# Sixteen gather buffers, eight result buffers and gathers ten units ahead in the expert stage of a fused attention and expert kernel

### What does this kernel compute?

```python
logits = sigmoid(einsum('bth,eh->bte', X, Wr))
topk_vals, topk_I = top_k(logits.transpose(0, 2, 1), k)            # k = 128 rows of each sequence
Xg = take_along_axis(X, idx_flat[:, :, None], axis=1).reshape(B, E, k, H)
Q, K, V = split(einsum('beki,eij->bekj', Xg, Wqkv), 3, axis=-1)    # Q and K then get a rotary turn
scores = where(topk_I[..., :, None] >= topk_I[..., None, :], Q @ K.T / sqrt(HP), -inf)
AV = einsum('bekm,bemd->bekd', softmax(scores), V) * topk_vals[..., None]
Xpre = einsum('bekj,eji->beki', AV, Wo)
out = zeros((B, T, H)).at[arange(B)[:, None], idx_flat].add(Xpre.reshape(B, E * k, H))
```

### What does the change do?

The buffers for gathered rows go from 8 to 16 and those for results from 4 to 8. To have room for 16, three tiles of the first stage (`trig`, `frac_abs`, `bound`) become slices of one tile `wide`, over which `xg` is laid; `xp` moves to the tile `retr`. GpSimd issues the gather of unit n + 10 before the scatter of unit n - 3. The expert rounds of TensorE and VectorE are 16 units long instead of 8, with ends of 21 and 19 unrolled steps; ScalarE keeps its rounds of 8.

```diff
+        wide = sb("wide", [P, 12 * HALF])
+        trig = wide[:, 0:8 * HALF].rearrange("p (s c n t) -> p s c n t", s=2, c=2, n=2)
+        frac_abs = wide[:, 8 * HALF:10 * HALF].rearrange("p (n t) -> p n t", n=2)
+        bound = wide[:, 10 * HALF:12 * HALF].rearrange("p (n t) -> p n t", n=2)
...
-        xg = trig_flat[:, 0:8 * GROW].rearrange("p (s w) -> p s w", s=8)
-        xp = trig_flat[:, 8 * GROW:8 * GROW + 4 * D].rearrange("p (s w) -> p s w", s=4)
+        xg = wide[:, 0:16 * GROW].rearrange("p (s w) -> p s w", s=16)
+        xp = retr[:, :, :, :].rearrange("p h c t -> p (h c t)").rearrange("p (s w) -> p s w", s=8)
...
+        def run_expert_rounds(eng, step):
+
+            for i in range(-5, 16):
+                step(i // 16, i % 16, i)
+            with eng.Fori(1, E - 1) as k:
+                for m in range(16):
+                    step(k, m, None)
+            for i in range(EXPERT_UNITS - 16, EXPERT_UNITS + 3):
+                step(i // 16, i % 16, i)
...
-                n = 8 * k + m
+                n = 16 * k + m
...
-                    wait(dve, scattered[u], 16 * (2 * k + (m - 3) // 4))
+                    wait(dve, scattered[(m - 3) % 8], 16 * (2 * k + (m - 3) // 8))
...
-            for n in range(-5, EXPERT_UNITS + 3):
-                ahead, behind = n + 5, n - 3
+            for n in range(-10, EXPERT_UNITS + 3):
+                ahead, behind = n + 10, n - 3
                 if ahead < EXPERT_UNITS:
-                    wait(pool, rope_done, ahead - 7)
+                    wait(pool, rope_done, ahead - 15)
                     nc.gpsimd.indirect_dma_start(
-                        out=xg[:, ahead % 8, :], out_offset=None, in_=xn_rows,
+                        out=xg[:, ahead % 16, :], out_offset=None, in_=xn_rows,
...
                 if behind >= 0:
                     pool.wait_ge(xp_done, behind + 1)
```

More of the change, by code:

```diff
@@ L122, in build @@
         frac = sb("frac", [P, 2, 2, HALF])
-        frac_abs = sb("frac_abs", [P, 2, HALF])
-        trig = sb("trig", [P, 2, 2, 2, HALF])
-        bound = sb("bound", [P, 2, HALF])
+        wide = sb("wide", [P, 12 * HALF])
+        trig = wide[:, 0:8 * HALF].rearrange("p (s c n t) -> p s c n t", s=2, c=2, n=2)
+        frac_abs = wide[:, 8 * HALF:10 * HALF].rearrange("p (n t) -> p n t", n=2)
+        bound = wide[:, 10 * HALF:12 * HALF].rearrange("p (n t) -> p n t", n=2)
         retr = sb("retr", [P, 2, FC, HALF])
@@ L151, in build @@
         w_fo = x_flat[:, 0:E * D].rearrange("p (e d) -> p e d", e=E)
-        trig_flat = trig[:, :, :, :, :].rearrange("p s c n t -> p (s c n t)")
         tanh_flat = tanhs[:, :, :, :].rearrange("p s n t -> p (s n t)")
-        xg = trig_flat[:, 0:8 * GROW].rearrange("p (s w) -> p s w", s=8)
-        xp = trig_flat[:, 8 * GROW:8 * GROW + 4 * D].rearrange("p (s w) -> p s w", s=4)
+        xg = wide[:, 0:16 * GROW].rearrange("p (s w) -> p s w", s=16)
+        xp = retr[:, :, :, :].rearrange("p h c t -> p (h c t)").rearrange("p (s w) -> p s w", s=8)
         xg_split = w_split[:, 0, :, :, :].rearrange("p c h d -> p (c h d)").rearrange(
@@ L211, in build @@
             "wr_col_done")]
-        gathered = [sem(f"gathered{i}") for i in range(8)]
-        scattered = [sem(f"scattered{i}") for i in range(4)]
+        gathered = [sem(f"gathered{i}") for i in range(16)]
+        scattered = [sem(f"scattered{i}") for i in range(8)]
         (xg_mm, xg_hi_done, xg_lo_done, wx_hi_done, wx_lo_done, qkv_mm,
@@ L451, in expert_step @@
             def expert_step(k, m, i):
-                n = 8 * k + m
+                n = 16 * k + m
                 if has(i, 0, EXPERT_UNITS):
-                    if m == 0:
-                        wait(pe, wx_lo_done, k + 2 if i is None else min(k + 2, 2 * E))
+                    if m % 8 == 0:
+                        wait(pe, wx_lo_done, 2 * k + m // 8 + 2 if i is None else min(2 * k + m // 8 + 2, 2 * E))
                     wait(pe, qkv_done, n)
@@ L458, in expert_step @@
                         wait(pe, xg_lo_done, n + 1)
-                    row = k // 2 % 2 * 2
+                    row = k % 2 * 2
                     for g, (xpart, wp) in enumerate(((1, 0), (0, 1), (0, 0))):
@@ L478, in expert_step @@
                     pe.matmul(ps[6 + (m - 3) % 2][:, 0:D], av_t[:, (m - 3) % 2, :],
-                              w_fo[:, (k + (m - 3) // 8) // 2, :], start=True, stop=True).then_inc(xp_mm, 1)
+                              w_fo[:, k + (m - 3) // 16, :], start=True, stop=True).then_inc(xp_mm, 1)
                 if has(i, -2, EXPERT_UNITS - 2):
-                    g = (m + 2) % 8
+                    g = (m + 2) % 16
                     wait(pe, xg_lo_done, n + 2)
-                    pe.wait_ge(gathered[g], 16 * (k + (m + 2) // 8) + 16)
+                    pe.wait_ge(gathered[g], 16 * (k + (m + 2) // 16) + 16)
                     for c in range(2):
@@ L496, in expert_step @@
                               start=True, stop=True).then_inc(av_mm, 1)
-            run_expert_steps(pe, expert_step)
+            run_expert_rounds(pe, expert_step)
         @block.scalar
@@ L896, in expert_step @@
                                             ).then_inc(xg_lo_done, 1)
-                if m == 3 and has(i, 0, EXPERT_UNITS - 16):
-                    split_lo(k + 2)
+                if m % 8 == 3 and has(i, 0, EXPERT_UNITS - 16):
+                    split_lo(2 * k + m // 8 + 2)
                 if has_out:
@@ L901, in expert_step @@
                     nc.vector.reciprocal(row_scale[:, u % 2:u % 2 + 1], denom[:, :]).then_inc(scale_done, 1)
-                    wait(dve, scattered[u], 16 * (2 * k + (m - 3) // 4))
+                    wait(dve, scattered[(m - 3) % 8], 16 * (2 * k + (m - 3) // 8))
                     wait(dve, xp_mm, n - 2)
                     wait(dve, scale_done, n - 2)
-                    nc.vector.tensor_scalar(xp[:, u, :], ps[6 + u % 2][:, 0:D], row_scale[:, u % 2:u % 2 + 1], None,
+                    nc.vector.tensor_scalar(xp[:, (m - 3) % 8, :], ps[6 + u % 2][:, 0:D], row_scale[:, u % 2:u % 2 + 1], None,
                                             ALU.mult).then_inc(xp_done, 1)
-            run_expert_steps(dve, expert_step)
+            run_expert_rounds(dve, expert_step)
         @block.gpsimd
@@ L993, in _ @@
             pool.wait_ge(ids_done, 1)
-            for n in range(-5, EXPERT_UNITS + 3):
-                ahead, behind = n + 5, n - 3
+            for n in range(-10, EXPERT_UNITS + 3):
+                ahead, behind = n + 10, n - 3
                 if ahead < EXPERT_UNITS:
-                    wait(pool, rope_done, ahead - 7)
+                    wait(pool, rope_done, ahead - 15)
                     nc.gpsimd.indirect_dma_start(
-                        out=xg[:, ahead % 8, :], out_offset=None, in_=xn_rows,
+                        out=xg[:, ahead % 16, :], out_offset=None, in_=xn_rows,
                         in_offset=bass.IndirectOffsetOnAxis(ap=row_ids[:, ahead:ahead + 1].bitcast(U32), axis=0)
-                    ).then_inc(gathered[ahead % 8], 16)
+                    ).then_inc(gathered[ahead % 16], 16)
                 if behind >= 0:
@@ L1007, in _ @@
                             ap=row_ids[:, behind:behind + 1].bitcast(U32), axis=0),
-                        in_=xp[:, behind % 4, :], in_offset=None, compute_op=ALU.add).then_inc(scattered[behind % 4], 16)
-            for g in range(4):
-                pool.wait_ge(scattered[g], 16 * EXPERT_UNITS // 4)
+                        in_=xp[:, behind % 8, :], in_offset=None, compute_op=ALU.add).then_inc(scattered[behind % 8], 16)
+            for g in range(8):
+                pool.wait_ge(scattered[g], 16 * EXPERT_UNITS // 8)
 def rope_rows():
```

### What does the profiler show before the change?

How to read it: one execution, slowest core, us unless ns; L and a number is a source line. 1 busy time by engine, 2 the same in 40 slices (tenths; PEclk the granted TensorE clock), 3 DMA queues, 4 the chain that set the end, 5 groups by cost and what they waited for, 6 DMA issues and landing times. The chain is left out here.

```text
span 1041.3 us, 17792 instructions
## 1 busy us (share of the span) xinstructions
PE 868.1 (83%) x4670; PEld 700.3 (67%) x4670; DVE 883.7 (85%) x2334; ACT 701.9 (67%) x1595; POOL 763.2 (73%) x748
## 2 busy tenths in 40 slices
PE   6899999999999999999974019888888888888884
PEld 4567777777777777777753019777777777777773
DVE  5699999999999999999988968877777777777774
ACT  4889998999999989999850006555555555555552
POOL 2378888888888888888771025888888888888885
PEclk8999999999999999999976559999999999999998
DMA  9567777877767877865461414555555555555554
GB/s 310 162 178 180 174 158 171 199 199 170 183 147 180 203 170 179 199 121 110 84 143 21 141 42 77 97 99 97 96 97 97 99 96 98 99 97 96 97 97 58
DMA packets 80743, 138.35 MB, mean 133 GB/s; under 512 B 23849, under 2 KB 61250, under 8 KB 80450
## 3 DMA queue, kind: packets, MB, share of 16 engines
q0 software_dynamic: 35840, 73.42, 42.8%
q1 hardware_dynamic: 43234, 62.94, 18.6%
q10 hardware_dynamic: 1632, 1.57, 0.5%
HBM read 69.75 MB, written 91.23 MB: 155 GB/s over the span
## 5 line engine op out<-in xcount | busy, mean ns | idle before, releaser
L1005 POOL DMA_INDIRECT out_x<-trig,row_ids x128 | 203.6, 1591 | 46.3 <-issue 37.8
L353 PE MATMUL kq_banks<-xn_split,w_split 128*128 128x512 f32 x768 | 196.0, 404 | 3.6 <-DVE frac L748 3.6
L999 POOL DMA_INDIRECT trig<-xn_rows,row_ids x128 | 129.1, 1009 | 77.7 <-DVE row_ids L832 38.9
L462 PE MATMUL kq_banks<-xn_split,w_split 128*128 (+1 forms) x768 | 168.2, 354 | 0.2 <-ACT sq_area L609 0.2
L353 PEld LDWEIGHTS kq_banks<-xn_split,w_split 128*128 128x128 f32 x768 | 140.8, 190 | 33.5 <-issue 4.6
L387 PE MATMUL proj_banks<-wo_c,retr 128*128 128x257 f32 x512 | 144.0, 408 | 19.5 <-DVE row_area L688 19.5
L756 DVE TENSOR_TENSOR_SCAN w_nat<-bank,bound 128x1024 f32<-128x1024 bf16 x64 | 146.1, 2283 | 0.4 <-POOL w_nat L945 0.4
L368 PE MATMUL bank<-xn_split,w_split 128*128 128x512 f32 x384 | 106.1, 411 | 29.1 <-DVE bound L718 29.1
L462 PEld LDWEIGHTS kq_banks<-xn_split,w_split 128*128 128x128 f32 x768 | 129.8, 190 | 0.6 <-ACT sq_area L609 0.6
L615 ACT ACTIVATE w_split<-kq_banks 128x256 fp32r<-128x256 f32 x128 | 49.0, 383 | 113.4 <-PE kq_banks L485 113.4
L368 PEld LDWEIGHTS bank<-xn_split,w_split 128*128 128x128 f32 x384 | 67.2, 188 | 73.1 <-DVE bound L718 61.6
(11 more groups left out here) (130 smaller groups left out, 2188.4 us busy)
## 6 DMA issues: line engine op xcount, KB each, us to landing
out_x<-row_area POOLq DMA_DIRECT2D x64, 512.0 KB, 6.2
x_sb<-in_L_attn_x SPq DMA_DIRECT2D x32, 512.0 KB, 3.6
xn_rows<-row_area SPq DMA_DIRECT2D x32, 512.0 KB, 3.4
xn_rows<-rope_rows SPq DMA_DIRECT2D x16, 384.0 KB, 11.2
row_area<-in_L_ffn_Wqkv SPq DMA_DIRECT2D x8, 384.0 KB, 6.0
trig<-xn_rows,row_ids POOLq DMA_INDIRECT x128, 3.0
out_x<-trig,row_ids POOLq DMA_INDIRECT x128
logit_rows<-lg_sb SPq DMA_DIRECT2D x64, 16.0 KB
```

What stands on the lines that cost most here:

```text
L353: mm = pe.matmul(bank[:, :], w_split[:, n, c, wp, f * P:(f + 1) * P], part[:, j, c, :], start=(g + c == 0), stop=(g + c == 3))
L462: mm = pe.matmul(ps[1][:, 0:QW], xg_split[:, m % 2, xpart, c * P:(c + 1) * P], w_cur[:, row + c, wp, :], start=(g + c == 0), stop=(g + c = ...
L999: nc.gpsimd.indirect_dma_start(out=xg[:, ahead % 8, :], out_offset=None, in_=xn_rows, in_offset=bass.IndirectOffsetOnAxis(ap=row_ids[:, ah ...
L1005: nc.gpsimd.indirect_dma_start(out=out_rows, out_offset=bass.IndirectOffsetOnAxis(ap=row_ids[:, behind:behind + 1].bitcast(U32), axis=0), ...
```

### How fast was the old version?

| what | value |
|---|---|
| median of 3 runs (lowest, highest) | 1043.75 us (1041.84, 1043.8) |
| the profiled execution: its time, its span | 1043.02 us, 1041.3 us |
| mean granted TensorE clock | 0.954 |
| VectorE busy over the span | 883.7 us (85%) |
| TensorE matmul busy over the span | 868.1 us (83%) |
| GpSimd busy over the span | 763.2 us (73%) |
| window 634 to 1016 us: GpSimd, TensorE, VectorE busy | 309.7, 334.9, 300.2 us of 382 |
| chain of waits, share of GpSimd's two indirect DMA lines | 18% and 11% |

### What happened to the run time?

New time over old: 0.9924, so faster.

The kernel with the change takes 1035.39 us, the median of 6 runs (1034.41 to 1036.41), against 1043.78 us before (1041.59 to 1044.96). The ratio is 0.9924 with a 95% interval of 0.9912 to 0.9936: some 8 us less, between 6.7 and 9.2. The profiled execution took 1036.41 us with a span of 1034.7 us, which is 6.6 us shorter than the span before.

What follows compares the result with a forecast made beforehand. The prediction took GpSimd's instruction stream to bound the expert stage at 3.2 us a unit. Filled idle time of 6.3 us plus 0.5 us at the end made 6.8 us less, about 1037 us, range 1034.5 to 1041.5 us.

Steps and rivals of the forecast that it cites:

- The expert stage is bound by GpSimd's instruction stream: Expert stage: GpSimd's gather, scatter and their issue cost 3.2 us a unit, about 410 us for 128 units, unchanged.
- TensorE's 51.9 us of waiting for late gathers: Expert stage: TensorE loses 51.9 us waiting for late gathers, while GpSimd's instruction stream, not buffer depth, sets the bound.
- Five gathers of 1.25 us: Start of the expert stage: five gathers at 0.95 + 0.30 us move into GpSimd's 7.11 us wait, filling 6.3 us.
- The waits for the last results: End of the expert stage: GpSimd's waits, such as 0.55 us, shrink to the 0.30 us issue, worth some 0.5 us.
- the predicted thirteen and eight: End of the expert stage: thirteen scatters instead of eight follow the last gather, about 24 us at 1.87 us each.
- From the last scatter's end to the span's end: After the expert stage's last scatter: the 7.7 us to the span's end stay.
- the predicted 6.8 us: Whole kernel: 6.3 us at the start plus 0.5 us at the end are saved, giving about 1037 us.
- The strongest way to the other side: Start of the expert stage: first result delayed by more than the filled idle time, some 8 us; 1045 us; slower 0.07.

### Why was the prediction right?

The main cause of the gain: GpSimd bounds the expert stage, and the change puts five more gathers into the idle time in which GpSimd had waited for the first result. Its wait there fell from 7.11 to 2.11 us, and all its idle time in the stage by 5.5 us, in a profiled span that is 6.6 us shorter. A kernel that runs ten units ahead for most of the stage, but fills nothing at the start, came out 0.9 us (at most 2.0) below the time before; one that fills the start and goes back to five units ahead from step 40 on keeps 6.5 of the 7.9 us.

- *The expert stage is bound by GpSimd's instruction stream; the rate of 3.2 us a unit stays.* Right. A gather of 0.985 us, a scatter of 1.596 us and twice 0.30 us of issue make 3.18 us after the change, and in the steady part GpSimd has no pause but the issue. The Trainium skill, "DMA: Bandwidth & Descriptors", section "SWDGE vs HWDGE vs iDMA", says that for a DMA issued from GpSimd the descriptors are computed in software by a GpSimd core. The trace fits this: a gather keeps GpSimd busy for about 1 us and a scatter for 1.6 us, before and after.
- *TensorE's 51.9 us of waiting for late gathers is not what there is to gain.* Right. Its wait fell to 38.6 us with the change, stood at 47.6 us in the kernel that goes back to five units ahead from step 40 on and keeps 6.5 us of the gain, and fell to 5.1 us with four result buffers instead of eight, at the change's own ratio. In that last kernel VectorE waits 86.4 us for scatters to land.
- *Five gathers of 1.25 us fill 6.3 us of the first wait, up to a first result at 634.05 us.* Right in the mechanism: the fourteen gathers ended at 633.25 us. The size was off by 1.3 us, since the wait shrank by 5.0 us only: the first scatter began at 635.36 us, because the second unit's six matmuls ran at the lower clock, 2.30 us instead of 1.32. The fourteen gathers don't bring this about: the same 2.30 us stand in the trace of the kernel that starts with nine gathers as before and gains its distance later, and 1.32 us in that of the kernel that starts with the same fourteen gathers and spends the distance at once. There the wait was 0.85 us, 6.3 us less than before, as predicted.
- *The waits for the last results shrink, worth 0.5 us.* Right: all idle time of GpSimd fell by 5.5 us (85.1 to 79.6), 5.0 of them at the start. (Fourteen scatters follow the last gather, and nine did before; the predicted thirteen and eight leave out the scatter of the last gather's own step.)
- *Not in the prediction: cheaper gathers.* The 256 instructions took 330.4 us instead of 332.7, and the gathers alone 126.1 us instead of 129.1. In the three kernels that run ten units ahead for all or most of the steady part the gathers took 126.1 to 126.5 us, in the five that run five or eight ahead there 127.4 to 129.2. So some 1 to 3 us of the gain go with the distance in the steady part, though not with a rate set by waits; the kernel that gains the distance late and fills nothing at the start gained 0.9 us in all, at most 2.0. What lengthens single gathers from 0.97 to 1.10 us is open. The Trainium skill, "GPSIMD Engine Reference", section "8. Key points", names contention with VectorE instructions in a 2-port mode or with two SBUF inputs; no run here shows that it is the cause.
- *Not in the prediction: a longer end.* From the last scatter's end to the span's end are 7.7 us in the profile before, predicted to stay, and 9.0 us after. All profiles of the altered kernels have 8.9 to 9.2 us there, whether nine or fourteen scatters follow the last gather, so the run of scatters is not the reason. The traces show where the time goes: GpSimd closes the program with a DRAIN instruction (not counted as busy in the page), which begins 2.5 us after the last scatter's end both before and after and takes 4.97 us before, 6.28 us after and 6.20 to 6.44 us in the altered kernels. All of these have the change's 12 more semaphores, its rounds and its tiles; which of them lengthens the DRAIN, no run shows.

The sum of the profiles is -5.5 of idle time, -2.3 of instructions and +1.3 at the end, -6.5 us for a span that is 6.6 us shorter. That the predicted 6.8 us were met so closely in the profiled execution is luck: the idle time filled at the start was put 1.3 us too large, the cheaper instructions and the longer end were not foreseen, and the three misses nearly cancel. The mechanism is no luck. By the ratio the gain was 7.9 us, 1.1 us more than predicted; the profiled execution is the longest of the six after the change.

*The strongest way to the other side was a first result delayed by longer unrolled ends or by fourteen gathers queued at once.* It didn't come. The kernel with the new rounds and the old distance has its first scatter 18.3 us after its first gather, as before, and takes the time of before; the one that puts fourteen gathers first and spends the distance at once has it after 18.2 us.

### What carries over to other kernels?

Where an engine issues all transfers of a stage and has no pause in its steady part, a deeper prefetch can't raise the rate; count instead how long that engine is idle while the pipeline fills, and how many later instructions can be moved there. The waits of the other engines showed here only which buffer runs out first: they vanished or moved to another engine at the same total time. An experiment that gives a lead back has to do so where the bound engine finds work ready, or it opens the idle time again.

### What did the runs show of the hardware?

The expert stage starts with TensorE at the lower clock (granted clock 0.50) after a stage of waiting, and the clock's rise moves by one group of matmuls between profiles: the same six matmuls took 1.32 to 1.42 us in four of the eight profiles and 2.30 us in the other four. Since the first result hangs on it, this alone moves GpSimd's first scatter by about a microsecond: it began 18.2 to 18.4 us after the first gather in the first four and 19.4 to 19.5 us after it in the others.

A gather kept GpSimd busy for mostly 0.95 us while the pipeline filled (1.11 and 0.99 us for the first two), and for 0.97 to 1.10 us in the steady part, before as after. The DRAIN with which GpSimd ends the program took 4.97 us in the kernel before and 6.20 to 6.44 us in the seven others.
